# Normalising moved from GpSimd to ScalarE in the front; linear attention's quotient taken in token rows

## The diff under test

Normalising (`xn`, `l_xn`, `xrow2`) moves from GpSimd to ScalarE, as an activation with scale 1/sd and bias -mean/sd. VectorE follows bn_stats with bn_aggr, and GpSimd makes the scale and bias in 8 operations where it took 13. The token row's tag stays on GpSimd (`tagged`). The normalising for attention and routing has its place in the list after "mid" 3 of the next pass rather than directly behind its statistics. In the linear attention the numerator and the denominators come out with tokens on the partitions, 128 numerators and 32 denominators a token in place of 128 and 128; the quotient is then transposed (`l_flip`) on TensorE and evicted by ScalarE before the projection. The preparing of the weights `k1` on ScalarE goes behind the first `xn`. The routing events of the last two passes lie later.

```diff
@@ -32,6 +32,8 @@
 LN_EPS = 1e-5
 LIN_EPS = 1e-15
 NE = 8
+LH = 32
+KVW = C + LH
...
-ACT_EVENTS = ("l_turn", "l_kv", "l_q", "g_turn")
+ACT_EVENTS = ("l_turn", "l_kv", "l_q", "l_flip", "g_turn")
 DVE_EVENTS = ("l_sum", "l_num", "l_proj", "g_lg", "g_rank")
-STATS_OPS = 13
+STATS_OPS = 8
...
     for c, a in enumerate(A_AT):
         for step, slot, what, e in ((2, 0, "l_turn", 0), (2, 1, "l_kv", 0), (2, 2, "l_kv", 1), (2, 3, "l_q", 0),
-                                    (2, 4, "l_sum", 0), (3, 0, "l_num", 0), (3, 2, "l_num", 1), (3, 4, "l_proj", 0)):
+                                    (2, 4, "l_sum", 0), (3, 0, "l_num", 0), (3, 1, "l_num", 1), (3, 3, "l_flip", 0),
+                                    (3, 4, "l_proj", 0)):
             beside.setdefault((a + step, slot), []).append((what, c, e))
     for c, at in enumerate(B_AT):
-        late = {14: ((1, 2), (1, 3), (1, 4)), 15: ((1, 5), (1, 5), (1, 5)), 13: ((2, 0), (2, 1), (2, 2))}
+        late = {14: ((1, 3), (1, 4), (2, 5)), 15: ((1, 5), (1, 5), (1, 5)), 13: ((2, 0), (2, 1), (2, 2))}
         for (step, slot), what in zip(late.get(at, ((2, 0), (2, 2), (2, 4))), ("g_turn", "g_lg", "g_rank")):
             beside.setdefault((at + step, slot), []).append((what, c, 0))
 
@@ -183,7 +186,9 @@
         layer = 1 if n in A_AT else 3
         yield "bn", CHUNK_OF[n], layer
         yield "stat", CHUNK_OF[n], layer
-        yield ("l_xn" if layer == 1 else "g_rows"), CHUNK_OF[n], 0
+
+    def rows(n):
+        yield ("l_xn" if n in A_AT else "g_rows"), CHUNK_OF[n], 0
 
     yield from ready(0)
     yield "turn_x", 0, 0
@@ -200,16 +205,21 @@
         yield from side(n, 1)
         yield "mid", n, 2
         yield from side(n, 2)
+        if n == PASSES - 1:
+            yield from rows(n - 1)
         if n + 1 < PASSES:
             yield "turn_x", n + 1, 0
             yield from ready(n + 2)
         yield "mid", n, 3
         yield from side(n, 3)
+        if 0 < n < PASSES - 1:
+            yield from rows(n - 1)
         if n + 1 < PASSES:
             yield "first", n + 1, 0
         yield from side(n, 4)
     yield "last", PASSES - 1, 0
     yield from turn_y(PASSES - 1)
+    yield from rows(PASSES - 1)
...
             for half in range(2):
                 for j in range(2):
                     t = 2 * half + j
-                    mm = pe.matmul(out[:, 256 * half:256 * half + 256], b.kv[:, t, 0:P], b.kv[:, t, P:3 * P],
+                    mm = pe.matmul(out[:, KVW * half:KVW * half + KVW], b.kv[:, t, 0:P], b.kv[:, t, P:P + KVW],
                                    start=j == 0, stop=j == 1)
             mm.then_inc(s["dve_full"], 1)
         elif what == "l_num":
-            pe.wait_ge(s["act_free"], ACT_TURN["l_q", c, 0] + 1)
-            rhs = b.qT[:, SEQ * e:SEQ * e + SEQ]
-            pe.matmul(out[:, SEQ:2 * SEQ], b.kvm[:, e, P:2 * P], rhs, start=True, stop=True)
-            pe.matmul(out[:, 0:SEQ], b.kvm[:, e, 0:P], rhs, start=True, stop=True).then_inc(s["dve_full"], 1)
+            if e == 0:
+                pe.wait_ge(s["act_free"], ACT_TURN["l_q", c, 0] + 1)
+            for j in range(2):
+                t = 2 * e + j
+                mm = pe.matmul(out[:, KVW * j:KVW * j + KVW], b.qT[:, P * t:P * t + P], b.kvm[:, e, :], start=True, stop=True)
+            mm.then_inc(s["dve_full"], 1)
+        elif what == "l_flip":
+            pe.wait_ge(s["dve_free"], DVE_TURN["l_num", c, 1] + 1)
+            for t in range(CT):
+                mm = pe.transpose(out[:, P * t:P * t + P], b.ratio[:, t, :], b.ident[:, :])
+            mm.then_inc(s["act_full"], 1)
         elif what == "l_proj":
+            pe.wait_ge(s["act_free"], ACT_TURN["l_flip", c, 0] + 1)
             for t in range(CT):
-                mm = pe.matmul(out[:, P * t:P * t + P], b.ratio[:, P * t:P * t + P], b.wp0[:, :], start=True, stop=True)
+                mm = pe.matmul(out[:, P * t:P * t + P], b.ratioT[:, P * t:P * t + P], b.wp0[:, :], start=True, stop=True)
...
+    def normalised(out, t):
+        return nc.scalar.activation(out, b.x[:, t, :], ACT.Identity, bias=b.ln[:, 0, t:t + 1], scale=b.ln[:, 4, t:t + 1])
+
+    def stats_are_in(c, layer):
+        act.wait_ge(s["stat"], STATS_OPS * (STAT_TURN[c, layer] + 1))
+
     for what, c, e in FRONT:
         if what in ACT_EVENTS:
             act.wait_ge(s["act_full"], ACT_TURN[what, c, e] + 1)
             src = bank[:, ACT_BANK, :]
 
-        if what == "turn_x":
+        if what == "xn":
+            stats_are_in(CHUNK_OF[c], 0 if c in A_AT else 2)
+            if c > 0:
+                act.wait_ge(s["xt_full"], c)
+            for j in range(CT):
+                ins = normalised(b.xn[:, j, :], CT * CHUNK_OF[c] + j)
+            ins.then_inc(s["xn_ready"], 1)
+            if c == 0:
+                act.wait_ge(b.loaded["ffn"], 16 * b.n_loads["ffn"])
+                act.wait_ge(b.signs, 5)
+                nc.scalar.activation(b.k1[:, :, :], b.k1u[:, :, :], ACT.Identity, bias=b.sc[:, 12:13],
+                                     scale=b.sc[:, 10:11]).then_inc(b.weights_ready, 1)
+        elif what == "l_xn":
+            stats_are_in(c, 1)
+            if c > 0:
+                act.wait_ge(s["act_full"], ACT_TURN["l_turn", c - 1, 0] + 1)
+            for j in range(CT):
+                ins = normalised(b.l_xn[:, j, :], CT * c + j)
+            ins.then_inc(s["l_xn"], 1)
+        elif what == "g_rows":
+            stats_are_in(c, 3)
+            if c == 0:
+                act.wait_ge(b.cleared, 16 * CLEARS)
+            if c > 1:
+                act.wait_ge(m[f"rows_{(c - 2) % RING}"], 128 * ((c - 2) // RING + 1))
+                act.wait_ge(s["act_full"], ACT_TURN["g_turn", c - 2, 0] + 1)
+            for j in range(CT):
+                t = CT * c + j
+                ins = nc.scalar.activation(b.xrow2[:, c % 2, j, :, 0:C], b.x[:, t:t + 1, :].to_broadcast([P, 2, C]),
+                                           ACT.Identity, bias=b.ln[:, 0, t:t + 1], scale=b.ln[:, 4, t:t + 1])
+            ins.then_inc(m["xn_ready"], 1)
+        elif what == "turn_x":
...
+        elif what == "l_flip":
+            nc.scalar.copy(b.ratioT[:, :], src).then_inc(s["act_free"], 1)
...
-        mean, diff, var, spare, r, t = (b.ln[:, k, tiles] for k in range(6))
-        even, odd = b.bn[:, tiles, 0:3], b.bn[:, tiles, 3:6]
+        shift, whole, minus, t, r = (b.ln[:, k, tiles] for k in range(5))
+        mean, var = b.mv[:, tiles, 0], b.mv[:, tiles, 1]
         pool.wait_ge(b.bn_done, CT * (BN_TURN[c, layer] + 1))
-        nc.gpsimd.tensor_tensor(mean, even[:, :, 1], odd[:, :, 1], ALU.add).then_inc(done, 1)
-        nc.gpsimd.tensor_tensor(diff, even[:, :, 1], odd[:, :, 1], ALU.subtract).then_inc(done, 1)
-        nc.gpsimd.tensor_tensor(var, even[:, :, 2], odd[:, :, 2], ALU.add).then_inc(done, 1)
+        nc.gpsimd.tensor_scalar(whole, var, LN_EPS, None, ALU.add).then_inc(done, 1)
+        nc.gpsimd.tensor_scalar(minus, mean, -1.0, None, ALU.mult).then_inc(done, 1)
+        pool.wait_ge(done, n + 2)
+        nc.gpsimd.tensor_tensor(r, whole, b.half_power[:, 0:CT], ALU.pow).then_inc(done, 1)
         pool.wait_ge(done, n + 3)
-        nc.gpsimd.tensor_scalar(mean, mean, 0.5, None, ALU.mult).then_inc(done, 1)
-        nc.gpsimd.tensor_tensor(diff, diff, diff, ALU.mult).then_inc(done, 1)
-        nc.gpsimd.tensor_scalar(var, var, 1.0 / C, LN_EPS, ALU.mult, ALU.add).then_inc(done, 1)
+        nc.gpsimd.tensor_tensor(t, r, r, ALU.mult).then_inc(done, 1)
+        pool.wait_ge(done, n + 4)
+        nc.gpsimd.tensor_tensor(t, t, whole, ALU.mult).then_inc(done, 1)
+        pool.wait_ge(done, n + 5)
+        nc.gpsimd.tensor_scalar(t, t, -0.5, 1.5, ALU.mult, ALU.add).then_inc(done, 1)
         pool.wait_ge(done, n + 6)
-        nc.gpsimd.tensor_scalar(diff, diff, 0.25, None, ALU.mult).then_inc(done, 1)
+        nc.gpsimd.tensor_tensor(r, r, t, ALU.mult).then_inc(done, 1)
         pool.wait_ge(done, n + 7)
-        nc.gpsimd.tensor_tensor(var, var, diff, ALU.add).then_inc(done, 1)
-        pool.wait_ge(done, n + 8)
-        nc.gpsimd.tensor_tensor(r, var, b.half_power[:, 0:CT], ALU.pow).then_inc(done, 1)
-        pool.wait_ge(done, n + 9)
-        nc.gpsimd.tensor_tensor(t, r, r, ALU.mult).then_inc(done, 1)
-        pool.wait_ge(done, n + 10)
-        nc.gpsimd.tensor_tensor(t, t, var, ALU.mult).then_inc(done, 1)
-        pool.wait_ge(done, n + 11)
-        nc.gpsimd.tensor_scalar(t, t, -0.5, 1.5, ALU.mult, ALU.add).then_inc(done, 1)
-        pool.wait_ge(done, n + 12)
-        nc.gpsimd.tensor_tensor(r, r, t, ALU.mult).then_inc(done, 1)
-        pool.wait_ge(done, n + 13)
-
-    def normalised(out, t):
-        return nc.gpsimd.tensor_scalar(out, b.x[:, t, :], b.ln[:, 0, t:t + 1], b.ln[:, 4, t:t + 1],
-                                       ALU.subtract, ALU.mult)
+        nc.gpsimd.tensor_tensor(shift, minus, r, ALU.mult).then_inc(done, 1)
...
-            if c > 0:
-                pool.wait_ge(s["xt_full"], c)
-            for j in range(CT):
```

(59 more changed lines are left out.)

## The program it belongs to

```python
def reference(...):
    x = L0_attn_x                              # (16, 256, 128)
    x = x + 0.5 * ffn0(layernorm(x))           # 256 -> 512 -> 512 -> 128, weights +-1
    x = x + linear_attention(layernorm(x))
    x = x + 0.5 * ffn0(layernorm(x))
    x = x + 0.5 * experts(layernorm(x))        # 8 experts, the best 2 of each token
    x = x + recursive_attention(layernorm(x))
    x = x + 0.5 * experts(layernorm(x))
    return x

def linear_attention(x):                       # 32 heads of 4 features
    q, k, v = relu(x @ Wqkv.T)                 # by heads
    v_pad = concat(v, 1)                       # the extra column sums k over the tokens
    vk = einsum("bnhe,bnhd->bhed", v_pad, k)
    vk_q = einsum("bhed,bnhd->bnhe", vk, q)
    y = vk_q[..., :4] / (vk_q[..., 4:] + 1e-15)   # one denominator per token and head
    return y @ Wproj.T + bias
```

## Where the time went without the edit

| | |
|---|---|
| time, median of 3 | 1776.5 us |
| the profiled execution's own time | 1776.04 us |
| its span | 1774.2 us |
| TensorE busy in the span | 1429.4 us (81%) |
| VectorE busy | 1026.7 us (58%) |
| ScalarE busy | 831.9 us (47%) |
| GpSimd busy | 692.0 us (39%) |
| TensorE by 40 slices of 44 us, in tenths | 5999977527995368999999999999999884329991 |
| GpSimd by the same slices | 5887678863553122222211122222121001745551 |

### One profiled run, no edit

The page is one execution under the profiler, slowest core; times in us unless marked ns, Lnnn a source line. Parts: engine busy times, 40 slices in busy tenths (PEclk is TensorE's granted clock), DMA queues, the critical chain, the costliest instruction groups (busy, mean ns, idle before and its releaser), DMA issues.

```text
span 1774.2 us, 32744 instructions
## 1 busy us (share of the span) xinstructions
PE 1429.4 (81%) x9906; PEld 1083.5 (61%) x9906; DVE 1026.7 (58%) x2701; ACT 831.9 (47%) x1417; POOL 692.0 (39%) x1275
## 2 busy tenths in 40 slices
PE   5999977527995368999999999999999884329991
PEld 4777765427995145666666666666666553319991
DVE  3676664331223655778777777887777774422224
ACT  3433322103553234667666666666666652105550
POOL 5887678863553122222211122222121001745551
PEclk9999998758998568999999999999999996559996
DMA  6600000006774301111111100111110000136774
GB/s 197 280 1 1 1 13 25 27 29 188 226 230 144 107 30 51 39 46 44 44 44 44 35 24 30 44 44 44 44 44 16 16 1 10 52 103 212 226 224 147
DMA packets 94846, 138.85 MB, mean 78 GB/s; under 512 B 13955, under 2 KB 71819, under 8 KB 92706
## 3 DMA queue, kind: packets, MB, share of 16 engines
q1 hardware_dynamic: 84050, 120.32, 21.5%
q0 software_dynamic: 9088, 16.88, 2.7%
q10 hardware_dynamic: 1616, 0.53, 0.1%
HBM read 88.71 MB, written 50.79 MB: 79 GB/s over the span
## 4 chain that ended last, share of the span: by engine, by line
PE 47%; DVE 6%; ACT 4%; issue 3%; DMA 3%; POOL 3%; SPq 0%; ACTq 0%; POOLq 0%; DVEq 0%
PE banks L1158 11%; PE banks L1173 11%; PE banks L1133 11%; PE banks L663 4%; PE banks L673 4%; POOL sorted L595 3%; ACT work L1268 3%; PE banks L1180 2%; DVE x L861 2%; PE banks L1139 2%; DVE m_rec L1394 1%; PE banks L1198 1%; DMA shared<-mixed 1%; DVE m_own L1394 1%; ACT q_rec L1263 1%
## 5 line engine op out<-in xcount | busy, mean ns | idle before, releaser
L1268 ACT ACTIVATE work<-banks 128x1024 f32<-128x1024 f32 x384 | 377.7, 1024 | 99.6 <-PE banks L1158 98.7
L1394 DVE TENSOR_REDUCE m_rec<-banks 128x2 fp32r<-128x512 f32 x512 | 335.0, 684 | 74.3 <-PE banks L1133 73.2
L1363 POOL TENSOR_SCALAR parts<-shared,headmask 96x256 fp32r<-96x256 f32 x256 | 117.5, 475 | 463.5 <-PE banks L1139 346.0
L706 ACT ACTIVATE work<-banks,work 128x256 f32<-128x256 f32 x312 | 147.7, 473 | 203.2 <-PE banks L663 203.2
L1133 PE MATMUL banks<-wide,q_rec 96*128 96x512 f32 x512 | 227.9, 453 | 5.3 <-DVE m_rec L1394 4.6
L602 POOL DMA_INDIRECT mixed<-shared,row_index x156 | 153.3, 983 | 168.2 <-DVE shared L836 140.6
L1394 DVE TENSOR_REDUCE m_own<-banks 128x2 fp32r<-128x512 f32 x256 | 170.0, 686 | 49.2 <-PE banks L1133 48.7
L673 PEld LDWEIGHTS banks<-work 128*128 128x128 f32 x1248 | 187.6, 192 | 15.8
L663 PE MATMUL banks<-xn,work 128*128 128x256 f32 x624 | 189.2, 388 | 0.0
L673 PE MATMUL banks<-work 128*128 128x128 f32 x1248 | 188.7, 275 | 0.0
L1158 PE MATMUL banks<-q_rec,wide 128*128 128x256 f32 x1024 | 176.7, 295 | 10.4 <-ACT q_rec L1263 6.5
(11 more groups left out here) (252 smaller groups left out, 2403.4 us busy)
## 6 DMA issues: line engine op xcount, KB each, us to landing
work<-in_experts SPq DMA_DIRECT2D x78, 578.0 KB, 4.0
sorted<-shared SPq DMA_DIRECT2D x16, 1032.0 KB, 17.0
xb<-sorted SPq DMA_DIRECT2D x78, 129.0 KB
shared<-mixed SPq DMA_DIRECT2D x16, 512.0 KB, 3.9
shared<-draft_k SPq DMA_DIRECT2D x48, 128.0 KB, 2.6
shared<-draft_q SPq DMA_DIRECT2D x48, 128.0 KB, 2.6
shared<-draft_rq SPq DMA_DIRECT2D x48, 128.0 KB, 2.6
draft_k<-splits SPq DMA_DIRECT2D x16, 256.0 KB, 2.0
```

The source lines that it names most:

```text
L706: nc.scalar.activation(b.h[:, n % 2, m, :], bank[:, m, 0:SLOTS], ACT.Gelu, bias=b.wb[:, n % DEPTH, 1024 + m:1025 + m]).then_inc(s["z_gelu" ...
L1268: nc.scalar.activation(b.p[:, k.slot("unit", P_SLOTS), :].rearrange("p (a n) -> p a n", a=2), bank[:, st:st + 2, :], ACT.Exp, scale=SCALE) ...
L1363: ins = nc.gpsimd.tensor_scalar(b.k_own[0:QK, 4 * g + h, :], b.k_parts[:, g, 0:SEQ], b.headmask[0:QK, h:h + 1], 1.0, ALU.mult, ALU.mult)
L1394: nc.vector.reduce_max(cols[:, t, at:at + 2 * step:step], src.rearrange("p (a n) -> p a n", a=2), AX.X).then_inc(s["s_free"], 1)
```

## Timing with the edit

Run time went up by 2.2%.

The changed kernel takes 1812.15 us (median of 4 runs, 1808.3 to 1816.99) where the kernel before takes 1775.47 (4 runs, 1768.26 to 1776.52). The ratio is 1.0217, with a 95% interval of 1.0177 to 1.0256: 37 us slower.

What follows compares the result with a forecast made beforehand. In the front, TensorE was taken to bound while chunks of both halves are in flight, GpSimd in the second half. Losses of 49 us less 37 saved made +12: 1788 us, range 1768 to 1808.

Steps and rivals of the forecast that it cites:

- About 7 us in which no eviction leaves ScalarE: Passes 0 to 5 and the start: ScalarE waits at `xn` for VectorE's and GpSimd's statistics, then normalises; about 7 us.
- 5 us at the start and in passes 0 to 2, 7 in 3 to 5, together 41: Late evictions, flipped ratios and projection of q leave TensorE without other work, costing 41 us up to pass 5.
- Four more passes lose 2 each: Added work ahead of the "first" evictions, net of narrower matmuls and a quotient needing fewer reciprocals, costs 8 us.
- 29 us saved after the last full pass and 2 in each of four before, 37 in all: End of the front: shorter statistics and routed rows on ScalarE open the last chunks' GpSimd chain, saving 37 us.
- The strongest way to the other side: TensorE's queue hides the evictions' delay, which costs 20 us, so the tail's saving wins: 1760 us; faster was given 0.24.

## Looking back

### Why the prediction was wrong

The direction and the mechanism were right; the size was off, in each of the three terms of the sum. I forecast 1788 us: 41 us lost at the start and in passes 0 to 5, 8 lost in the four passes after them, 37 regained at the end of the front, +12 in all. Measured were 49.3 lost up to pass 5, 17.0 lost in passes 6 to 10 and 29.6 regained, +36.7, and the 1812 lay above my range of 1768 to 1808. The three errors, 8.3, 9.0 and 7.4 us, all pointed the same way.

The main cause of the measured outcome is ScalarE's wait for the statistics of the first norm. ScalarE does its list in order; the normalising that was moved onto it stands directly behind statistics which VectorE, in order too, reaches only after its remainder of "turn_x", and that remainder needs ScalarE's own "turn_x". It stood still once at the start and once in each of passes 0 to 5, 35.9 us in all (5.1 each), and every later eviction with it. With those statistics placed most of a pass earlier in the list, and no instruction taken away, the kernel fell from 1812.2 to 1781.0 us; with the normalising for the feed-forward layer and for attention back on GpSimd (there in a shorter form than before, 0.454 us for 0.794) and only the routed rows left on ScalarE, it took 1751.7, 24 us less than before the change. The normalising alone, without the new quotient, took 1813.9; the new quotient alone 1783.0. So the loss belongs to the normalising, not to the turned rows (the quotient's rows, transposed on TensorE and evicted by ScalarE), though the profile names the turned rows' eviction as the one that TensorE waits for (22.1 us): in the three passes that hold 18.4 of this it is merely the next one in the queue behind the wait.

The wait isn't the whole of the loss. Of the 66.3 us that passes 0 to 10 lost, 34.0 went with the early statistics: 41.3 up to pass 5, against 7.3 more lost behind it. Of the 32.3 left the new quotient alone has 7.5; with the normalising for the feed-forward layer and for attention back on GpSimd 7.8 were left. So by subtraction some 25 us remain for ScalarE's added work standing ahead of its evictions and for the lower clock that TensorE then shows (0.87 to 0.88 in passes 6 to 9 with the early statistics). No run separated these two. The lengths of passes give an estimate of their shares: with the early statistics a pass at the full clock took 24.4 us where it took 22.7 with that normalising back on GpSimd, 1.7 a pass for the added work, and the passes at 0.87 took 27.2, another 2.8.

The steps one by one:

- "About 7 us in which no eviction leaves ScalarE", in six passes and at the start. Right as a mechanism: from the end of "turn_x" to the first eviction behind the wait the trace shows 6.7 us in pass 4 (134.3 to 141.0). The parts were off against each other: four aggregations took 0.38 us where I had 0.8, four normalisings 1.65 where I had 1.3.
- "5 us at the start and in passes 0 to 2, 7 in 3 to 5, together 41." Measured 49.3 by the end of pass 5: 11.3 for the start and pass 0, 7.6 and 1.8 for passes 1 and 2, 9.5 in each of passes 3 to 5. The first four of these come to 20.7 where the sum had 20, spread otherwise; the error is in passes 3 to 5. The 9.5 hold 6.1 of waiting before the projection of q, and "first" after it takes 4.2 us (143.2 to 147.4) where it took 2.0: the sum had no term for TensorE's clock, which the rows show at 0.89 and 0.83 in two such passes and at 1.00 in the passes before the change. In 1.2 GHz stretches the blocks' matmuls start 0.43 us apart, in 2.4 GHz ones 0.23.
- "Four more passes lose 2 each", net of the relief from the new quotient. This is the step that failed most, 17 us for 8: passes 6 to 9 lost 5.0, 3.4, 3.4 and 5.4, and pass 10 lost nothing. ScalarE puts four normalisings for attention, 1.64 us, ahead of the four evictions of "first"; VectorE's remainders and the projection's add follow those, and TensorE waits 3.08 us for that add in passes 6 to 8 where it waited 1.55. The new quotient was no relief but a cost: the turned rows and the quotient's second half bring 1.3 of the loss a pass, as the run with the new quotient alone shows (22.4 us a pass against 21.1, and 7.4 more for the kernel). Passes 6 and 9, which lost most, also ran at a granted clock of 0.93 and 0.94.
- "29 us saved after the last full pass and 2 in each of four before, 37 in all." Measured 23.0 and 6.6. The chain of the last chunks opened as told, GpSimd without the routed rows between statistics and scatter. It is shorter by less: four scatters of 10 us with two statistics between still stand one behind the other, from 386.9 to 438 us. The prediction gave no parts for the 29, so which of them was sized wrong stays open.
- The strongest way to the other side, that the delayed evictions hide behind TensorE's queue, did not happen: TensorE's busy time in 25 us fell from 23.45 to 16.40.

On the size of a normalising: the Trainium skill's page "ScalarE: Activation LUTs", section "What ACT_TABLE_LOAD costs", gives an activation 186 ns and 0.833 ns a column, and about 93 ns more for each operand that is a column of values. For 128 columns with scale and bias this makes 479 ns, by estimate; the trace agrees, with 484 to 486 ns on average for one and 1.65 us for four that overlap. I had taken 0.33 us for one.

### What to carry to other kernels

Work that moves to an engine which walks its list in order brings its inputs' wait along, and that wait stops everything behind it: before moving, ask what the new engine would be waiting for at that place, and put the producer of it a stage earlier in the list. The engine that the profile names as releasing the bottleneck may be only the next one in the queue behind such a wait; its own wait line tells more. And split a mixed move before judging it: here the routed rows were worth moving (with only them on ScalarE the kernel took 1751.7 us, 1775.5 before) and the rest of the normalising, moved with them, cost more than they brought.

### What the runs showed of the hardware that was not expected

- GpSimd's tensor_scalar over 128x128 with two column operands took 0.79 to 0.80 us as subtract and multiply in the kernel before and 0.454 as multiply and add with only the routed rows on ScalarE, 96 of each.
- With the statistics placed earlier, the same wait of about 3.1 us on TensorE was followed by the full clock in one pass and by the lower one in another of the same kernel (24.4 us at 1.00, 27.2 at 0.87, the same work for TensorE), so that equal passes differ by 2.8 us. The Trainium skill's page "TensorE: Matmul & The Clock Gate", section "What's actually happening", says that the clock passes through a gate which takes only two levels; the trace agrees, with runs of matmuls 0.23 us apart and runs 0.43 apart.
- Four bn_aggr took 0.38 us beside 0.87 for the four bn_stats they follow, and spared GpSimd five operations: 3.1 us of statistics in place of 4.3.
